# The attention maximum taken over t alone, half a round ahead of the scores

## The diff under test

The maximum is now taken over t alone; since the leaky ReLU is monotone, s of the node is added to that maximum afterwards. Each table row holds t also as three bf16 pieces per head, stored by a further DMA with 12 bytes for each row. In a round these pieces are packed, turned by one product, spread to a row of 256 numbers, and broadcast to all partitions by four products. VectorE adds a large negative number for slots outside the node and takes the maximum in one instruction for each head. s and the running maximum are cut into bf16 pieces and expanded to the slots together, by 4 products of bf16. ScalarE writes two tiles from the turned mask instead of one. The mask is laid out with the 4 blocks innermost. The loops are unrolled, and the gathers read their indices straight from the table of slots.

```diff
-TW = 260
+PW = TCOL + HEADS
+TW = PW + 3
...
+                        sp.dma_start(wh_table.rearrange("(t p) c -> p t c", p=P)[:, :, PW:TW], t_part[:, :, :]).then_inc(t_out, 16)
...
                 def _(g):
-                    def gather(k):
-                        sl = k.slot(RING)
-                        g.wait_ge(idx_ready, k.v + 1)
-                        if k.past(RING):
-                            g.wait_ge(agg_ps, k.v - (RING - 1))
-                        g.nop(nofuse=True)
+                    for k in range(GROUPS):
+                        if k >= RING:
+                            g.wait_ge(agg_ps, k - RING + 1)
                         for c in range(SUB):
...
+                            g.indirect_dma_start(G[k % RING][:, c, :], None, wh_table,
+                                                 bass.IndirectOffsetOnAxis(ap=slot_idx[0][:, k, c:c + 1], axis=0)).then_inc(got[k % RING], 16)
...
-                    repeat(act, GROUPS, RING, [(0, index), (3, members), (7, fades), (7, weigh)])
+                        act.activation(member[k % MRING], pM[:, :, :], ACT.Exp, scale=-BIG).then_inc(member_ready, 1)
+                        if k >= 2:
+                            act.wait_ge(reduced, HEADS * (k - 1))
+                        act.activation(outside[k % 2], pM[:, :, :], ACT.Copy, scale=-BIG).then_inc(outside_ready, 1)
...
+                    steps_of([(4, falls), (2, members), (4, fades), (4, weigh)])
...
+                        pe.transpose(t_turn, t_flat[k % 2], identb[:, :]).then_inc(t_turned, 1)
...
+                            last = pe.matmul(pX[k % 2][:, c, :, :], spread_to[:, c, :], t_row[k % 2][0:TROWS, :, :], start=True, stop=True)
...
+                            last = pe.matmul(pE[:, NARROW * c:NARROW * (c + 1)], member[k % MRING][:, c, :],
+                                             cut[k % 4][:, PIECES - 1:, :].rearrange("p i q -> p (i q)").bitcast(BF16).rearrange("p (x b) -> p x b", b=2)[:, :, 1],
+                                             start=True, stop=True)
...
-                    repeat(pe, GROUPS, RING, [(5, transpose_masked), (2, transpose_other), (3, expand_s), (7, aggregate), (5, expand_m)])
+                    steps_of([(4, expand), (2, turn_t), (1, turn_other), (6, aggregate), (2, bound)])
...
-                        v.tensor_tensor(other[k.slot(RING)], iotab[:, None, :].to_broadcast(full),
-                                        slot_locb[0][:, bass.ds(k.v, 1), :].rearrange("p g j -> p (g j)")[:, :, None].to_broadcast(full),
-                                        ALU.not_equal).then_inc(other_ready, 1)
+                        v.tensor_tensor(other[k % RING], iota4[:, :, :], slot_locb[0][:, k, None, :].to_broadcast(full), ALU.not_equal).then_inc(other_ready, 1)
...
+                        v.tensor_copy(t_flat[k % 2].rearrange("p (c x) -> p c x", c=SUB), G[k % RING][:, :, PW:TW].bitcast(BF16)).then_inc(t_packed, 1)
...
+                        v.tensor_tensor(t_row[k % 2][0:TROWS, :, :], t_turn[:, None, :].to_broadcast(two),
+                                        of_head[:, :, None].to_broadcast(two), ALU.mult).then_inc(t_spread, 1)
...
+                            v.tensor_tensor_reduce(out=masked, in0=pX[k % 2][:, :, h, :], in1=outside[k % 2], scale=1.0, scalar=-BIG,
+                                                   op0=ALU.add, op1=ALU.max, accum_out=tile_max[k % 2][:, h:h + 1]).then_inc(reduced, 1)
...
-                        v.tensor_scalar(drop[k.slot(2)][:, :], above[k.slot(2)][:, :], 0.0, None, ALU.min).then_inc(drop_ready, 1)
...
-                    repeat(v, GROUPS, RING, [(2, others), (8, add), (6, exponent), (4, score), (5, reduce), (4, leaky), (5, running), (4, mask), (5, drops)])
+                    steps_of([(2, pack_t), (3, reduce), (3, top_score), (4, sum_pieces), (3, top_leaky), (4, score), (3, running), (4, leaky), (3, cut_bits),
+                              (4, exponent), (3, cut_rest), (2, spread_t), (0, others), (7, add(0)), (7, add(1))])
```

More of the change, by code:

```diff
@@ L72 @@
 EPS = 1e-5
-TW = 260
 HW = HD + 1
 TCOL = 2 * HW
+PW = TCOL + HEADS
+TW = PW + 3
+TPC = HEADS * PIECES
+TROWS = SUB * TPC
 class Step:
@@ L212, in build @@
         hT = [sb(f"hT{i}", [P, 2, P]) for i in range(2)]
-        proj = [sb(f"proj{i}", [P, TW + 2]) for i in range(2)]
+        proj = [sb(f"proj{i}", [P, PW]) for i in range(2)]
         stats = sb("stats", [P, TILES, 6])
-        Wx = sbe("Wx", [P, 2, TW + 2])
+        Wx = sbe("Wx", [P, 2, PW + 2])
         b_in = sbe("b_in", [1, DIM])
@@ L506, in _ @@
                             v.tensor_copy(w_to[:, h * HW:h * HW + HD], w_rows[:, h * HD:(h + 1) * HD])
-                            for c, a in ((TCOL + h, HD), (TW + h, 0)):
+                            for c, a in ((TCOL + h, HD), (PW + h, 0)):
                                 chain(v.tensor_tensor_reduce(out=prod[q], in0=w_rows[:, h * HD:(h + 1) * HD], in1=abc[q, a:a + HD],
@@ L788, in build @@
         inv_part = sb("inv_part", [P, TILES, PIECES, RELS], BF16)
+        keep = Carve(ARENA - 1500)
+        SM = keep([TILES, 2 * HEADS])
+        left = keep([TILES, HEADS])
+        t_part = keep([TILES, TPC // 2])
+        bit_mask = keep([PIECES, 1], I32)
+        iota4 = keep([P, SUB], BF16)
+        band = keep([SUB, HEADS])[0:TROWS]
+        of_head = keep([HEADS])[0:TROWS]
+        of_col = keep([SUB])[0:TROWS]
+        spread_to = keep([SUB, P], BF16)[0:TROWS]
         carve = Carve()
@@ L817, in _ @@
                             sp.dma_start(rec_in[i][0:m, n, :], rows[q * P:q * P + m, :]).then_inc(rec_ld, 16)
+                    sp.wait_ge(parted, 1)
+                    with nc.allow_non_contiguous_dma(reason="the pieces of two numbers of a row"):
+                        sp.dma_start(wh_table.rearrange("(t p) c -> p t c", p=P)[:, :, PW:TW], t_part[:, :, :]).then_inc(t_out, 16)
+                    sp.wait_ge(t_out, 16)
+                @block.gpsimd
+                def _(g):
+                    g.memset(band[:, :, :], 1.0).then_inc(banded, 1)
+                    g.wait_ge(banded, 1)
+                    g.affine_select(out=band[:, :, :], in_=band[:, :, :], compare_op=ALU.is_ge, fill=0.0, base=0,
+                                    pattern=[[-TPC, SUB], [-PIECES, HEADS]], channel_multiplier=1).then_inc(banded, 1)
+                    g.wait_ge(banded, 2)
+                    g.affine_select(out=band[:, :, :], in_=band[:, :, :], compare_op=ALU.is_ge, fill=0.0, base=PIECES - 1,
+                                    pattern=[[TPC, SUB], [PIECES, HEADS]], channel_multiplier=-1).then_inc(banded, 1)
                 @block.tensor
@@ L838, in chain @@
                         v.wait_ge(p3, n[0])
+                    t_of = t_part[:, :, :].bitcast(BF16).rearrange("p t (h i) -> p t h i", i=PIECES)
+                    chain(v.tensor_copy(left[:, :, :], TS[:, :, 0:HEADS]))
+                    for i in range(PIECES):
+                        chain(v.tensor_copy(t_of[:, :, :, i], left[:, :, :]))
+                        if i + 1 < PIECES:
+                            chain(v.tensor_tensor(left[:, :, :], left[:, :, :], t_of[:, :, :, i], ALU.subtract))
+                    v.tensor_copy(SM[:, :, 0:HEADS], TS[:, :, HEADS:2 * HEADS])
+                    v.memset(SM[:, :, HEADS:2 * HEADS], -BIG)
+                    for i in range(PIECES):
+                        v.memset(bit_mask[:, i, :], -2 ** (8 * i))
+                    v.tensor_copy(iota4[:, :, :], iota[:, :, None].to_broadcast([P, P, SUB]))
+                    v.tensor_copy(eps[:, :], eps[:, :]).then_inc(parted, 1)
+                    v.wait_ge(banded, 3)
+                    v.tensor_tensor(of_head[:, :], band[:, 0, :], band[:, 1, :], ALU.add)
+                    chain(v.tensor_tensor(of_col[:, :], band[:, :, 0], band[:, :, 1], ALU.add))
+                    for c in range(2, SUB):
+                        chain(v.tensor_tensor(of_head[:, :], of_head[:, :], band[:, c, :], ALU.add))
+                    v.tensor_copy(spread_to[:, :, :], of_col[:, :, None].to_broadcast([TROWS, SUB, P]))
                     v.wait_ge(rec_ld, 32 * len(blocks))
@@ L880, in build @@
         MRING = 4
+        LAST = 8
         carve = Carve(ACCW)
         G = [carve([SUB, TW]) for _ in range(RING)]
-        member = [carve([SUB, P]) for _ in range(MRING)]
-        other = [carve([SUB, P], BF16) for _ in range(RING)]
-        masked = [carve([HEADS, SUB, P]) for _ in range(2)]
+        member = [carve([SUB, P], BF16) for _ in range(MRING)]
+        outside = [carve([SUB, P], BF16) for _ in range(2)]
+        masked = carve([SUB, P])
+        other = [carve([P, SUB], BF16) for _ in range(RING)]
@@ L886, in build @@
         weight = [carve([HEADS, SUB, P]) for _ in range(2)]
[L887 to L893, removed]
@@ L894, in build @@
-        expo = [sb(f"expo{i}", [P, SUB, HEADS]) for i in range(2)]
+        t_row = [carve([HEADS, P], BF16) for _ in range(2)]
+        t_flat = [carve([TROWS], BF16) for _ in range(2)]
```

(210 more changed lines are left out.)

72 lines of the change are left out of this document (21 added, 51 removed).

## The program it belongs to

```python
h = relu(layernorm(x))
Wh = (h @ W_w + W_b).reshape(N, 2, 128)
s = einsum('nhd,d->nh', Wh, a[:128])
t = einsum('nhd,d->nh', Wh, a[128:])
e = leaky_relu(s[src] + t[dst], 0.2)
m = segment_max(e, src, N)
ex = exp(e - m[src])
alpha = ex / segment_sum(ex, src, N)[src]
x = x + segment_sum(alpha[:, :, None] * Wh[dst], src, N)
# second layer: sixteen relations, a product for each, mean by relation and destination
```

## Baseline

| what | value |
|---|---|
| device time, median of 3 | 4221.14 us (4215.0 to 4222.94) |
| the profiled execution | 4214.19 us, span 4212.5 us |
| PE busy | 3372.6 us (80%) |
| DVE busy | 2763.4 us (66%) |
| POOL busy | 2498.7 us (59%) |
| ACT busy | 1766.7 us (42%) |
| gathers of the attention stage, 1024 | 1036.2 us busy, 1012 ns of one |
| idle in front of those gathers | 360.9 us |

### Profiler output for the unedited kernel

How to read it: one execution, slowest core, us unless ns; L and a number is a source line. 1 busy time by engine, 2 the same in 40 slices (tenths; PEclk the granted TensorE clock), 3 DMA queues, 4 the chain that set the end, 5 groups by cost and what they waited for, 6 DMA issues and landing times. The chain is left out here.

```text
span 4212.5 us, 83069 instructions
## 1 busy us (share of the span) xinstructions
PE 3372.6 (80%) x19886; PEld 2614.7 (62%) x19887; DVE 2763.4 (66%) x6925; ACT 1766.7 (42%) x5369; POOL 2498.7 (59%) x2953
## 2 busy tenths in 40 slices
PE   0199995799999999999928999999766666666664
PEld 0067774699999999999923444444355554544453
DVE  9989885878777877777775434343355555555553
ACT  0011110456555655555511222222166666666663
POOL 0057675677777777777702333333277777777774
PEclk9999999999998999989868999999977878888886
DMA  3112122344444444443642323232233333333336
GB/s 116 27 22 20 20 20 44 86 100 102 101 101 102 101 101 101 101 101 101 87 106 91 139 119 139 119 139 119 120 102 103 103 104 103 104 104 103 103 103 126
DMA packets 175653, 400.68 MB, mean 95 GB/s; under 512 B 76126, under 2 KB 106037, under 8 KB 169302
## 3 DMA queue, kind: packets, MB, share of 16 engines
q0 software_dynamic: 126336, 254.22, 25.7%
q1 hardware_dynamic: 49238, 145.51, 9.0%
HBM read 277.27 MB, written 122.20 MB: 95 GB/s over the span
## 5 line engine op out<-in xcount | busy, mean ns | idle before, releaser
L918 POOL DMA_INDIRECT arena<-wh_table,idx_ring x1024 | 1036.2, 1012 | 360.9 <-issue 295.5
L1348 POOL DMA_INDIRECT arena<-rel_table,slot_idx x880 | 847.8, 963 | 279.7 <-issue 173.9
L1404 PE MATMUL rA<-arena 128*128 128x256 f32 x1760 | 618.5, 513 | 337.4 <-DMA arena<-rel_table,slot_idx 182.2
L1404 PEld LDWEIGHTS rA<-arena 128*128 128x128 f32 x1760 | 431.9, 257 | 437.6 <-ACT arena L1371 178.1
L1452 DVE TENSOR_TENSOR X<-X,rA 128x256 f32 x880 | 369.3, 420 | 492.8 <-PE rA L1404 490.8
L1298 PE MATMUL qH<-arena,hT 128*128 128x512 f32 x1568 | 687.7, 596 | 0.0
L1156 POOL TENSOR_TENSOR inv_deg<-inv_deg,arena 128x16 f32 x880 | 260.3, 296 | 648.1 <-POOL inv_deg L1156 428.9
L936 ACT ACTIVATE arena<-arena,expo 128x128 f32<-128x128 bf16 x2048 | 623.1, 390 | 5.8 <-DVE expo L1063 5.8
L996 PE MATMUL pA<-arena 128*128 128x129 f32 x4096 | 576.8, 299 | 0.9 <-ACT arena L936 0.9
L366 POOL DMA_INDIRECT records<-arena x156 | 352.2, 2258 | 349.6 <-ACT arena L407 305.0
L996 PEld LDWEIGHTS pA<-arena 128*128 128x128 f32 x4096 | 532.6, 210 | 1.1 <-ACT arena L936 1.1
(11 more groups left out here) (231 smaller groups left out, 4926.4 us busy)
## 6 DMA issues: line engine op xcount, KB each, us to landing
rel_table<-arena SPq DMA_DIRECT2D x49, 2048.0 KB, 6.2
arena<-wh_table,idx_ring POOLq DMA_INDIRECT x1024
arena<-rel_table,slot_idx POOLq DMA_INDIRECT x880
wh_table<-proj SPq DMA_DIRECT2D x49, 130.0 KB, 2.3
arena<-wh_table SPq DMA_DIRECT2D x49, 130.0 KB, 2.1
X<-in_x SPq DMA_DIRECT2D x1, 6144.0 KB
out<-X SPq DMA_DIRECT2D x1, 6144.0 KB
arena<-in_L_gnn_W_r SPq DMA_DIRECT2D x2, 2048.0 KB
```

Source lines behind the costliest of these rows:

```text
L918: g.indirect_dma_start(G[sl][:, c, :], None, wh_table, bass.IndirectOffsetOnAxis(ap=idx_ring[sl][:, c:c + 1], axis=0)).then_inc(got[sl], 16)
L1348: g.indirect_dma_start(G1[k % RING][:, c, :], None, rel_table, bass.IndirectOffsetOnAxis(ap=slot_idx[1][:, k, c:c + 1], axis=0)).then_inc( ...
L1404: pe.matmul(qA[c][:, 0:DIM], W1[sl][:, c, :], G1[k.slot(RING)][:, c, :], start=True, stop=True).then_inc(agg1, 1)
```

## Timing with the edit

The edit cost 14.3% of the run time.

The changed kernel takes 4825.2 us (median of 4, 4822.36 to 4826.22) against 4220.53 us of the kernel before: a ratio of 1.1434, 95% interval 1.1414 to 1.1454, or some 605 us more. The profiled execution has a span of 4822.8 us.

What follows compares the result with a forecast made beforehand. The prediction took GpSimd's gathers and their issue to bound the attention stage at about 5.25 us a round. From about 4221 us, 13 us of gain against some 7 us of cost gave 4215 us, range 4150 to 4290.

Steps and rivals of the forecast that it cites:

- GpSimd sets the pace, 5.25 us a round: Attention stage: four gathers of 1.013 us, each plus 0.30 us of issue, set the round; 256 rounds take about 1345 us.
- The new chain is about 10 us over two rounds, 5.0 a round: Attention stage: the steps from the reduction to the broadcast, with hand-overs, were to stay just under the gathers' 5.25 us.
- At 5.5 us a round, 4285 us: Attention stage: strongest case against the forecast, the new chain takes over the pace, adding 256 x 0.25 us; slower had chance 0.35.
- The gather may drop from 1.013 towards 0.95 us, a gain of up to 64 us: GpSimd's gathers: moving the lowering to ScalarE and shortening the mask could free up to 0.25 us a round.
- the fifth that was counted: GpSimd's gathers: the share of the possible 64 us gain put into the forecast, 13 us.
- 7 us for the store of t and one more round of lag after the last gather: Costs set against the gain: the extra store, mostly behind the records' arrival, and a longer end of the attention stage.

## Review

### Why the prediction was wrong

The main cause of the measured 605 us: the new order of steps closes a circle of waits between TensorE and ScalarE in every single round. The products with the gathered rows of one round release the weight buffer; ScalarE then makes the weights, and after them the two copies of the turned mask; only then may TensorE turn the next mask, and only behind that stand the next products. With the weights made one round later, and nothing else edited, the kernel took 4170.2 us instead of 4825.2; with the turning moved behind the products instead, 4167.33 us.

- **"GpSimd sets the pace, 5.25 us a round": right for the kernel before, wrong for the one after.** After the change GpSimd waited 190.5 us of 500 for TensorE's products, against 3.7 before. With the weights one round later it set the pace again: 394 gathers in 500 us, 5.08 us a round.
- **"The new chain is about 10 us over two rounds, 5.0 a round": this is the step that failed.** The sum went from the reduction through exponents, weights, copies, turning and products to the broadcast, and that chain does span two rounds. But the prediction took the longest loop for the binding one. The part of it from the weights to the products, with the wait for one of two weight buffers, closes in one round. The sum's own terms for this part, 2.44 + 1.2 + 0.4 + 2.03, already make 6.07 us, more than the gathers' 5.25. With TensorE kept at full clock by 8 idle products a round it measured 6.05 us, and in the changed kernel itself 7.65 us. So the durations were good for full clock (weights 2.52, copies 1.20 to the turning, turning 0.39, products 2.00 us); leaving out the circle of one round was the fault. It is read from the lags: weights at 4 and products at 6 with two buffers means "the products of this very round".
- **"At 5.5 us a round, 4285 us" as the bad case: the direction was named and the size missed.** A chain through ScalarE and TensorE did take over the pace, but it was the circle of one round and not the chain of two that was named, and the round became 7.65 us. Full clock was taken for the products (2.03 us). In the changed kernel TensorE waits 2.7 us on average for ScalarE's copies in each round (174.9 us in 65 rounds), the mean granted clock from 1500 to 2000 us fell from 0.92 to 0.66, between the levels of 2.4 and 1.2 GHz, and the products took 3.6 us a round (234.0 us in 65). The Trainium skill (TensorE: Matmul & The Clock Gate, section "HAM oscillation — how this bites in real kernels") describes a kernel whose waits for DMA between short bursts of products throttle the clock again for each burst. Here the wait is for ScalarE; this trace agrees that such waits cost the clock, with 0.66, and with 1.00 once the same wait was filled with idle products.
- **How the loss divides.** With the 8 idle products in TensorE's wait and nothing else edited the kernel took 4400.81 us, so 424 us belong to the low clock within the circle; with the weights one round later as well it took 4174.28 us, so a further 227 us belong to the circle at full clock. Outside the circle a lower clock cost nothing: with the later weights alone the clock was 0.81 and the time 4170.2 us, as good as at 1.00.
- **"The gather may drop from 1.013 towards 0.95 us, a gain of up to 64 us": right, and larger than the fifth that was counted.** Over the whole stage a gather took 965 ns in the changed kernel and 963 with the weights one round later, against 1012 before. There the 1024 gathers took 986.4 us instead of 1036.2, which is about the 47 us by which that kernel was faster than the kernel before measured beside it (4170.2 against 4217.16). Before, 251 of the 1024 gathers overlapped both VectorE's small lowering (a TENSOR_SCALAR of up to 0.30 us) and the mask, and took 1.20 us on average; the 151 that overlapped the mask alone took 0.97. So the lowering is the likelier cause there, but not the only one: with the weights one round later and no lowering on VectorE, 62 gathers still took over 1.1 us, every one while the mask ran. No run separates the two. The Trainium skill (SBUF — State Buffer, section "Who interferes with whom") counts tensor_scalar among the operations that, under conditions on their operands, can shut GpSimd out of a shared port, and says that the one issued first keeps it for its whole instruction. That would fit the lowering, which is on ScalarE now; no run here shows the port itself.
- **"7 us for the store of t and one more round of lag after the last gather": too much.** The first gather starts 1.25 us later, and from the last gather to the end it is 0.4 us less.

### What to carry to other kernels

In a pipeline of fixed lists with lags, write down for every wait which round it points to: the lag of the waiter, plus the depth of the buffer, against the lag of what it waits for. Here that is 4 + 2 against 6, the same round. A circle of waits makes a round as long as its whole length divided by the number of rounds that it spans, and the circle with the largest quotient binds: here 6.05 us over one round, and not about 10 us over two. Where no engine is full and each names another as its releaser, one lag or one place in a list may be all the difference: here it was 655 us of 4825 for one lag, and 658 for one place in TensorE's list.

### What the hardware showed that was not expected

- Adding work to TensorE made the kernel faster by 424 us: 8 idle products of f32 in each round, put where it waited for ScalarE, kept the granted clock at 1.00 instead of 0.66, and the products with the rows went from 3.6 us a round down to 2.00.
- TensorE enters the attention stage slow in both kernels. In the kernel before, the first products with the rows (L996) took 3.79 us and the next 2.03:

```profile
787.74 3.79 PE L996 MATMUL pA<-arena 128*128 128x129 f32 x16
...
794.35 2.03 PE L996 MATMUL pA<-arena 128*128 128x129 f32 x16
```

In the changed kernel the waits of 2.9 us for ScalarE's copies, ahead of the turning of the mask (L1028), begin right behind the first products (L1058), and the next ones stay slow:

```profile
781.85 0.59 PE L1028 MATMUL pM<-identb,arena 128*128 128x128 bf16 x4 [1.46 <-ACT arena L990]
...
786.87 3.75 PE L1058 MATMUL pA<-arena 128*128 128x129 f32 x16
...
794.42 0.59 PE L1028 MATMUL pM<-identb,arena 128*128 128x128 bf16 x4 [2.91 <-ACT arena L990]
...
794.80 3.24 PE L1058 MATMUL pA<-arena 128*128 128x129 f32 x16
...
802.22 3.75 PE L1058 MATMUL pA<-arena 128*128 128x129 f32 x16
```

- At the start of the stage the column of the granted clock and the durations disagree. The windows of the changed kernel (busy us and instructions of PE, PEld, DVE, ACT and POOL, then the clock, the DMA share and GB/s) show 1.00 up to 785 us. Yet the turning at 781.85 us took 0.59 us, as it did at 794.42 us with a granted clock of 0.50, and not 0.39 us as with the idle products at a clock of 1.00. So the windows do not show when the clock fell:

```profile
775.00:785.00 10.00, 4.79 (x33) 2.38 (x31) 7.61 (x36) 5.86 (x20) 7.56 (x9) 1.00 0.51 101
785.00:795.00 10.00, 5.60 (x34) 5.03 (x35) 6.20 (x35) 5.08 (x17) 7.56 (x9) 0.95 0.41 109
795.00:805.00 10.00, 7.09 (x43) 6.59 (x43) 4.45 (x22) 3.65 (x12) 7.56 (x9) 0.67 0.40 100
805.00:815.00 10.00, 7.58 (x43) 5.91 (x42) 4.32 (x20) 4.65 (x16) 5.60 (x6) 0.53 0.47 84
```

- The mask on VectorE, 512 numbers of bf16, took 0.42 us on average with the 4 blocks innermost, against 0.69 us before with the compared number held still along the innermost axis.
